# A transformer layer on eight cores: early fillers and VectorE's rounding copies moved, the leaky function given to ScalarE

### What is the reference?

```python
x = x + attention(mixture(x, cond_64))     # block 1 and 2
x = x + ffn(cond_attention(x, mask))       # block 3 and 4

# mixture: 8 experts, top 2, and a shared expert; the conditioning vector enters the router's logits
gp = leaky(einsum('th,ehm->etm', x, w_gate))          # leaky(v) = v if v >= 0 else 0.01 * v
up = einsum('th,ehm->etm', x, w_up)
y  = sum over the top 2 of weight * (gp * up) @ w_down  +  leaky(x @ sw_gate) * (x @ sw_up) @ sw_down

# attention: 16 heads of 8, softmax over the heads (axis=1), then w_proj and b_proj
# cond_attention: layer norm, q of 16 heads of 64, one shared k and v head, a null key, l2-normalised q and k,
#   a bias from a small network of relative positions (two layers of layer norm and silu), causal mask,
#   softmax, out @ Wout, layer norm
# ffn: twice: rmsnorm, router with top 2 of 8, swiglu (w1, w3: 128 x 256; w2: 256 x 128), residual
```

### Which lines change?

- Mixture: ScalarE applies the leaky function (Prelu, slope 0.01) as it copies the gates out of PSUM; VectorE's three leaky instructions go. `rel_center(0)` moves from before the gates to after the transposes of the weights, `rel_spread(0)` to after the mixture's last product, and the steps that follow them on the other engines move too. The fillers before the gates are 5, not 4.
- First attention: `wproj_c` is copied after the exponentials. Of `wout_center`'s eight products only four are made here, the other four in the conditioned attention's softmax; `wout_copy(1)` moves behind ScalarE's first exponential there. The position network's last product is four small ones instead of one with a four times wider operand. The products `bias_mm` stand in other places.
- VectorE makes all four `split_hi` in one go, instead of two there and one each before the keys and before the first scaling, and `mk` stands before `bias`.
- Fillers in the conditioned attention: 2 before `scores(0)` and 1 after it are new; of the 13 in the softmax 3 go.

```diff
-WARM = {"start": 7, "gates": 4}
+WARM = {"start": 7, "gates": 5}
@@ TensorE
-            pe.wait_ge(s["made"], 3)
-            rel_center(0)
             warm(WARM["gates"], 7)
...
-            rel_spread(0)
+            pe.wait_ge(s["made"], 3)
             pe.wait_ge(s["rt_w"], 1)
...
             mm.then_inc(s["spread_mm"], 1)
+            rel_center(0)
...
             mm.then_inc(s["yT_mm"], 1)
+            rel_spread(0)
...
-            wout_center(0, 6)
+            wout_center(0, 4)
+            pe.wait_ge(s["rel_pre"], 2)
+            pe.matmul(ps[:, 1, 0:CH], pair_at("last_row"), pair_at("b2"), start=True, stop=False)
             pe.wait_ge(s["rel_silu_late"], 1)
-            pe.matmul(ps[:, 1, 0:CH], rel_c[:].rearrange("p b k -> p (b k)"), main_at("rel_w2"), start=True, stop=False)
-            pe.matmul(ps[:, 1, 0:CH], pair_at("last_row"), pair_at("b2"), start=False, stop=True).then_inc(s["rel_h_mm"], 1)
+            for b in range(NB):
+                mm = pe.matmul(ps[b * SEQ:(b + 1) * SEQ, 1, 0:CH], rel_c[:], main_at("rel_w2"), start=False, stop=True)
+            mm.then_inc(s["rel_h_mm"], 1)
...
-            wout_center(6, HP)
-            pe.wait_ge(s["pT_b"], 2)
+            pe.wait_ge(s["rel_bd"], 1)
+            bias_mm(0, 3)
             pe.wait_ge(s["v_b"], 1)
...
             mm.then_inc(s["ob_mm"], 1)
-            pe.wait_ge(s["rel_bd"], 1)
-            bias_mm(0, 3)
+            bias_mm(3, 6)
...
             pe.matmul(ps[:, 3, 0:D], oT_b[:], wproj_c[:], start=False, stop=True).then_inc(s["xc_mm"], 1)
-            bias_mm(3, 6)
+            bias_mm(6, SEQ // NB).then_inc(s["bias_mm"], 1)
...
-            bias_mm(6, SEQ // NB).then_inc(s["bias_mm"], 1)
             pe.wait_ge(d["wq"], 16)
-            pe.wait_ge(s["wout_c"], 2)
+            pe.wait_ge(s["wout_c"], 1)
...
             query_squares(0)
+            pe.wait_ge(s["xc_read"], 1)
+            warm(2, 3)
             pe.wait_ge(s["kTb"], 2)
             pe.wait_ge(s["kTb_null"], 2)
-            pe.wait_ge(s["xc_read"], 1)
             scores(0)
+            warm(1, 3)
             pe.wait_ge(s["v_c"], 1)
             query_squares(1)
             scores(1)
...
-            pe.wait_ge(s["c_sub"], 1)
-            warm(2, 6)
+            wout_center(4, HP)
             pe.wait_ge(s["c_scaled"], 2)
-            warm(2, 6)
+            warm(1, 6)
             pe.wait_ge(s["c_biased"], 2)
             warm(2, 6)
...
             pe.wait_ge(s["c_sub"], 2)
             warm(2, 6)
+            pe.wait_ge(s["wout_c"], 2)
             values(0)
@@ ScalarE
+            def leaky(o, i):
+                return act.activation(o, i, ACT.Prelu, alpha=LEAKY_SLOPE)
...
-            rel_squares(0)
             for half in range(2):
                 act.wait_ge(s["gate_mm"], half + 1)
-                copy(gate_s[:, 2 * half:2 * half + 2, :].rearrange("p u t -> p (u t)"), ps[:, 4 + half, 0:2 * P]).then_inc(s["gate_s"], 1)
+                leaky(h_a[:, 2 * half:2 * half + 2, :].rearrange("p u t -> p (u t)"), ps[:, 4 + half, 0:2 * P]).then_inc(s["gate_s"], 1)
             act.wait_ge(s["gate_mm"], 3)
-            copy(gate_s[:, PAIRS, :], ps[:, 3, 0:P]).then_inc(s["gate_s"], 1)
-            rel_tanh(0)
+            leaky(gate_s[:], ps[:, 3, 0:P]).then_inc(s["gate_s"], 1)
+            rel_squares(0)
...
             copy(yT[:], ps[:, 0, 0:P]).then_inc(s["yT"], 1)
+            rel_tanh(0)
...
-            act.wait_ge(s["wc_mm"], 1)
-            copy(wproj_c[:], ps[:, 2, 0:D]).then_inc(s["wproj_c"], 1)
...
             act.preload_act_table_set(LOG_SET)
+            act.wait_ge(s["wc_mm"], 1)
+            copy(wproj_c[:], ps[:, 2, 0:D]).then_inc(s["wproj_c"], 1)
...
+            wout_copy(0)
...
             exponential(0)
+            wout_copy(1)
             split_hi(5)
             split_hi(6)
             exponential(1)
@@ GpSimd
-            pool.tensor_tensor(rel_c[:], rel_u[:].unsqueeze(1).broadcast_to([P, NB, SEQ]),
-                               rel_b[:].unsqueeze(1).broadcast_to([P, NB, SEQ]), ALU.add).then_inc(s["rel_silu_late"], 1)
+            pool.tensor_tensor(rel_c[:], rel_u[:], rel_b[:], ALU.add).then_inc(s["rel_silu_late"], 1)
@@ VectorE
-                dve.scalar_tensor_tensor(half_of(h_a, half), half_of(gate_s, half), 0.01, half_of(gate_s, half),
-                                         ALU.mult, ALU.max).then_inc(s["leaky"], 1)
-            dve.wait_ge(s["gate_s"], 3)
-            dve.scalar_tensor_tensor(gate_s[:, PAIRS, :], gate_s[:, PAIRS, :], 0.01, gate_s[:, PAIRS, :],
-                                     ALU.mult, ALU.max).then_inc(s["leaky"], 1)
-            rel_pre(0)
...
+            rel_pre(0)
             rel_silu(0)
...
-            split_hi(0)
-            split_hi(1)
+            for e in range(HIGH_DVE):
+                split_hi(e)
+
+            dve.wait_ge(s["ssk"], 1)
+            dve.wait_ge(s["k_floor"], 1)
+            dve.tensor_scalar(mk[:], ssk[:], k_floor[:], None, ALU.max).then_inc(s["k_square"], 1)
...
-            dve.wait_ge(s["ssk"], 1)
-            dve.wait_ge(s["k_floor"], 1)
-            dve.tensor_scalar(mk[:], ssk[:], k_floor[:], None, ALU.max).then_inc(s["k_square"], 1)
...
-            split_hi(2)
             dve.wait_ge(s["kdT_mm"], 1)
...
-            split_hi(3)
             scale(0)
```

More of the change, by code:

```diff
@@ L45 @@
 NEG = -1.0e30
+LEAKY_SLOPE = 0.01
 LN_EPS, RMS_EPS = 1e-5, 1e-6
@@ L144, in layer_kernel @@
         ones = nc.const_aps.tensor(1.0, (P, BANK), mybir.dt.bfloat16)
-        rel_a, rel_g, rel_b, rel_t, rel_c = *(sb(f"rel_{n}", [P, SEQ]) for n in "agbt"), sb("rel_c", [P, NB, SEQ])
+        rel_a, rel_g, rel_b, rel_t, rel_c = *(sb(f"rel_{n}", [P, SEQ]) for n in "agbt"), sb("rel_c", [P, SEQ])
         rel_u = sb("rel_u", [P, SEQ])
@@ L163, in layer_kernel @@
             ("kept", [E]), ("top", [1]), ("den", [1]), ("inv", [1]), ("w", [E]))} for i in range(1 + LOOPS)]
-        gate_s = sb("gate_s", [P, PAIRS + 1, P])
+        gate_s = sb("gate_s", [P, P])
         cond_sb = sb("cond_sb", [G, NB, SEQ])
@@ L212, in layer_kernel @@
         s = {n: sem(f"s_{n}") for n in (
-            "made tie cond leaky logits gate_mm up_mm rt_nmax rt_exp rt_w spread_mm gate_s h_w h_up rows_mm rows yT_mm yT "
+            "made tie cond logits gate_mm up_mm rt_nmax rt_exp rt_w spread_mm gate_s h_w h_up rows_mm rows yT_mm yT "
             "rel_in_mm rel_a rel_a_late rel_c_mm rel_ss rel_g rel_half rel_half_mm rel_pre rel_tanh rel_silu rel_silu_late rel_h_mm rel_bd "
@@ L219, in layer_kernel @@
             "null_ss kTb_zero kTb_null k_gain wc_mm wproj_c wout_c xT_b w13_hi w13_hi_dve w13_lo w13_lo_late "
-            "qk_mm vb_mm qT_b kj v_sb v_b sb_mm b_max b_sub b_exp b_sum b_inv b_prob pTb_mm pT_b ob_mm oT_b xcT_mm xc_mm xb_mm xb "
+            "qk_mm vb_mm qT_b kj v_sb v_b sb_mm b_max b_sub b_exp b_sum b_inv b_prob pTb_mm pT_b pT_b_high ob_mm oT_b xcT_mm xc_mm xb_mm xb "
             "xgT xc_read k_floor k_square inv_var rstd half_log kv_mm ssk rk kd kdT_mm kTb v_c qc_mm qT qT_high sq_q_low sq_q_high ssq_mm mq rq "
@@ L356, in _ @@
             pe.wait_ge(d["main"], 16)
-            pe.matmul(ps[:, 1, 0:SEQ], main_at("rel_w1"), rel_c[:, 0, :], start=True, stop=True).then_inc(s["rel_in_mm"], 1)
+            pe.matmul(ps[:, 1, 0:SEQ], main_at("rel_w1"), rel_c[:], start=True, stop=True).then_inc(s["rel_in_mm"], 1)
             pe.wait_ge(s["qT_b"], 1)
@@ L407, in _ @@
                     mm.then_inc(s["pTb_mm"], 1)
-            wout_center(6, HP)
-            pe.wait_ge(s["pT_b"], 2)
+            pe.wait_ge(s["rel_bd"], 1)
+            bias_mm(0, 3)
             pe.wait_ge(s["v_b"], 1)
-            for b in range(NB):
-                for g in range(AG):
+            for g in range(AG):
+                pe.wait_ge(s[("pT_b", "pT_b_high")[g // 2]], 1)
+                for b in range(NB):
                     mm = pe.matmul(ps[g * 32:(g + 1) * 32, 2, b * SEQ:(b + 1) * SEQ],
@@ L669, in _, with wout_copy @@
             act.preload_act_table_set(LOG_SET)
+            act.wait_ge(s["wc_mm"], 1)
+            copy(wproj_c[:], ps[:, 2, 0:D]).then_inc(s["wproj_c"], 1)
             act.wait_ge(s["pTb_mm"], 1)
             copy(pT_b[:, 0:2, :].rearrange("p g t -> p (g t)"), ps[:, 4, 0:2 * P]).then_inc(s["pT_b"], 1)
-            for c in range(2):
+            def wout_copy(c):
                 act.wait_ge(s["wc_mm"], c + 2)
                 copy(wout_c[:, 4 * c:4 * c + 4, :].rearrange("p c n -> p (c n)"), ps[:, 6 + c, :]).then_inc(s["wout_c"], 1)
+            wout_copy(0)
             act.wait_ge(s["xcT_mm"], 1)
@@ L916, in rel_silu @@
                 dve.wait_ge(s["rel_tanh"], n + 1)
-                dve.scalar_tensor_tensor(rel_c[:, 0, :], rel_t[:], 1.0, rel_b[:], ALU.add, ALU.mult).then_inc(s["rel_silu"], 1)
+                dve.scalar_tensor_tensor(rel_c[:], rel_t[:], 1.0, rel_b[:], ALU.add, ALU.mult).then_inc(s["rel_silu"], 1)
             dve.wait_ge(d["early"], 16)
@@ L929, in half_of @@
```

(16 more changed lines are left out.)

### Where does the old version spend its time?

One profiled execution on the slowest core, in us unless ns is written; L12 is line 12 of the kernel. 1 busy time (PEld: TensorE's weight loads), 2 busy tenths in 40 slices (PEclk: granted clock), 3 DMA queues, 4 the chain that ended last, 5 costly groups with the idle time before them and its releaser, 6 DMA issues.

```text
span 68.2 us, 1654 instructions; the slowest of 8 cores (65.5 to 68.2 us)
## 1 busy us (share of the span) xinstructions
PE 60.6 (89%) x628; PEld 46.1 (68%) x630; DVE 39.7 (58%) x128; ACT 34.0 (50%) x92; POOL 22.7 (33%) x51
## 2 busy tenths in 40 slices
PE   5999999979699999559899897999999799999960
PEld 2355689857588888446332466887899688789940
DVE  0017328525795535999990054779993067999420
ACT  5204042324875566398520459296952429695300
POOL 5430530035447818980798000660000050000000
PEclk9999999999999999995555999999999999999999
DMA  0888999999998100000000000000000000000001
GB/s 0 236 79 204 301 336 327 297 323 304 341 312 312 82 10 0 5 5 10 0 0 0 0 10 0 0 0 0 0 0 0 0 0 5 0 10 0 0 0 38
DMA packets 2172, 6.05 MB, mean 89 GB/s; under 512 B 370, under 2 KB 1140, under 8 KB 1780
## 3 DMA queue, kind: packets, MB, share of 16 engines
q1 hardware_dynamic: 2164, 5.94, 28.8%
HBM read 5.88 MB, written 0.07 MB: 87 GB/s over the span
## 4 chain that ended last, share of the span: by engine, by line
PE 82%; issue 4%; ACT 4%; DVE 4%; POOL 2%; ACTq 0%
PE ps L288 15%; PE ps L552 11%; PE ps L517 6%; PE ps L520 6%; PE ps L523 5%; PE ps L536 4%; PE ps L469 4%; PE ps L318 3%; PE ps L371 2%; PE ps L340 2%; PE ps L295 1%; PE ps L460 1%; PE ps L294 1%; PE ps L332 1%; PE ps L396 1%
## 5 line engine op out<-in xcount | busy, mean ns | idle before, releaser
L288 PE MATMUL ps<-const-bfloat16-1.0 128*128 128x512 bf16 x24 | 10.8, 613 | 1.2 <-PEq L1210 0.8
L737 ACT ACTIVATE tanh_f<-ps,st_half_t 128x256 f32<-128x256 f32 x16 | 7.1, 469 | 1.6 <-PE ps L523 1.0
L793 POOL TENSOR_TENSOR w_lo<-w_sb,w_hi 128x512 fp32r<-128x512 f32 x6 | 7.8, 1329 | 0.0
L288 PEld LDWEIGHTS ps<-const-bfloat16-1.0 128*128 128x128 bf16 x26 | 3.6, 148 | 5.9 <-issue 5.7
L517 PE MATMUL ps<-w_hi,nT_hi 128*128 128x512 f32 x16 | 6.7, 416 | 0.9 <-ACT nT_hi L619 0.9
L1132 DVE SCALAR_TENSOR_TENSOR h_f<-ps,rt_w,a_f 128x256 f32<-128x256 f32 x16 | 6.9, 473 | 0.0
L520 PE MATMUL ps<-w_lo,nT_hi 128*128 128x512 f32 x16 | 6.4, 402 | 0.0
L856 POOL TENSOR_TENSOR st_half_t<-st_ms,power 128x1 f32<-128x1 f32 x2 | 1.1, 550 | 15.4 <-DVE st_ms L1115 9.5
L523 PE MATMUL ps<-w_hi,nT_lo 128*128 128x512 f32 x16 | 5.9, 391 | 0.0
L1127 DVE SCALAR_TENSOR_TENSOR a_f<-tanh_f,ps 128x256 f32<-128x256 f32 x16 | 5.9, 410 | 0.0
L619 ACT ACTIVATE hT_f<-ps 128x512 f32<-128x512 f32 (+1 forms) x8 | 4.4, 544 | 2.6 <-PE ps L536 1.6
(11 more groups left out here) (224 smaller groups left out, 129.3 us busy)
## 6 DMA issues: line engine op xcount, KB each, us to landing
w_sb<-in_w SPq DMA_DIRECT2D x3, 1024.0 KB, 13.7
woutT_sb<-in_w_outT SPq DMA_DIRECT2D x1, 512.0 KB, 8.2
wq_sb<-in_w_q SPq DMA_DIRECT2D x1, 512.0 KB, 9.5
gates_sb<-in_gates SPq DMA_DIRECT2D x1, 320.0 KB, 2.8
ups_sb<-in_ups SPq DMA_DIRECT2D x1, 320.0 KB, 6.0
downs_sb<-in_downs SPq DMA_DIRECT2D x1, 320.0 KB, 6.1
wqkv_sb<-in_w_qkv SPq DMA_DIRECT2D x1, 192.0 KB, 6.3
att_sb<-in_att SPq DMA_DIRECT2D x1, 192.0 KB, 6.6
```

What stands on the lines that cost most here:

```text
L288: pe.matmul(ps[:, bank, :], ones[:, 0:P], ones, start=True, stop=True)
L737: act.activation(tanh_f[:, e, :], ps[:, GU_BANKS[e], 0:F], ACT.Tanh, scale=st[l]["half_t"][:]).then_inc(s["tanh_f"], 1)
L793: pool.tensor_tensor(w13_lo[:, e, :], w13_sb[:, e, :], w13_hi[:, e, :].bitcast(F32), ALU.subtract).then_inc(s["w13_lo"], 1)
```

### What were the times without the change?

| | before |
|---|---|
| measured times, median (range) of 3 | 69.84 us (69.42 to 69.85) |
| the profiled execution, its own time | 69.94 us |
| its span, slowest core (all cores) | 68.2 us (65.5 to 68.2) |
| TensorE busy, matmuls | 60.6 us, 89% |
| VectorE, ScalarE, GpSimd busy | 39.7, 34.0, 22.7 us |
| filler matmuls (L288) | 24 records, 10.8 us |
| chain of waits, share on TensorE | 82%, of it L288 15% |

### What did the forecast say?

TensorE was taken to bound the kernel nearly everywhere, in the conditioned attention's softmax with fillers. 3.8 us behind the softmax, 0.6 upstream and nothing for the mixture make 4.4, less 0.4 for gaps: 65.8 us, between 64.5 and 68.8.

### Faster or slower?

Run time went down by 7.9%.

The changed kernel takes 64.31 us (median of 4 runs, 64.05 to 65.33), against 69.81 us for the kernel before beside it: a ratio of 0.921, 95% interval 0.916 to 0.926, 5.5 us less. The profiled execution took 64.35 us, its slowest core 62.6 us.

The account below looks back on a forecast made before the run.

Parts of the forecast that it names:

- the main mechanism: Conditioned attention's softmax: fillers around the first scores and moved casts keep the clock at 1.00, so fillers stop delaying the values.
- the term for the mixture: Mixture: counted as nothing; gates start sooner, but VectorE's `kj` now stands behind the late position steps.
- what follows the softmax starts 3.8 us earlier: Behind the conditioned attention's softmax: the feed-forward part starts at 37.95 instead of 41.77 us, counted from 35.67 us.
- Upstream 0.6 us net: Before the softmax's end: two products leave the path, 0.5 us, the cast gives up to 1.2, ScalarE pays some back.
- 0.4 us off for gaps: Taken off the 4.4 us sum, for gaps that a fixed order opens anew; no place named.
- 1.1 (0.5 + 1.2 - 0.6): ScalarE's payback upstream, its copy waiting for TensorE before the second exponential: 0.5 and 1.2 us gained, 0.6 net.

### Why the prediction fell short

The prediction said 65.8 us, 4.0 us less than before, with a range from 64.5 to 68.8; the kernel takes 64.31 us, 5.5 less. The direction and the main mechanism were right. The step that failed is the term for the mixture, which the prediction put at nothing: a second gain of the same kind was there, of about 1.7 us.

The main cause of the outcome is that TensorE no longer works at half its rate, in two stretches. In the softmax: before, TensorE was busy for 1.37 of 3.00 us ahead of it, the granted clock then fell to 0.50 (1.2 GHz), and eleven fillers took 4.81 us and held up the values. With three fillers put into those gaps of the old kernel and nothing else changed, the clock stays at 1.00, twelve fillers take 2.73 us, and the kernel takes 66.84 us, 3.1 us less. The fillers are enough for it but not the only way: in the changed kernel, where VectorE's casts no longer hold up the keys, the clock stays in most cores even without the three fillers (in six of eight in the profiled execution). In the mixture: with the whole of that part of the change added to those three fillers the kernel takes 65.1 to 65.2 us, another 1.7 us less (1.1 us if two longer executions, each with one long core, are taken in).

Point by point:

- "The clock stays at 1.00, and what follows the softmax starts 3.8 us earlier." Right. From the end of the second half's transpose to the feed-forward part it took 41.77 - 35.67 = 6.10 us before and takes 35.99 - 33.52 = 2.47 us, 3.63 us less. Of the 0.19 us missing, 0.14 are the wait between the transpose and the second values. The three fillers alone, in the kernel before, bring this stretch to 2.91 us.
- "The mixture's changes I count as nothing." This is the step that failed. The first product behind the mixture (of the first attention's queries and keys) starts at 12.32 in place of 14.48 us on the slowest core, 2.16 us earlier. I had weighed the moved work (earlier gates against a later `kj`, the first attention's keys), and there the count was fair: the three cores that were early already in the kernel before start that product at 11.76 to 12.12 us, and the changed kernel's at 11.74 to 12.70. What the prediction passed over is that the fillers ahead of the gates took 0.43 us each, where they take 0.22 us at the full rate, although the windows give a granted clock of 1.00. It rested on the slowest core alone, while the cores together show both cases: in five of eight cores the four fillers behind the position network's two centring products took 1.71 us, in three 0.87 us. With only those two products put back among the fillers of the changed kernel, four cores of eight are late again (2.13 us for five fillers against 1.09), and the kernel takes 65.5 us in place of 64.3. Since the time is that of the slowest core, one late core in eight is enough. That the lighter path alone gives the gain is out: the early cores with the products back have spans of 60.8 to 61.1 us, not longer than the changed kernel's 61.1 to 62.6.
- "Upstream 0.6 us net, and 0.4 us off for gaps." On the slowest core the two came to nothing together: it is 2.16 us earlier at the mixture's end and 2.15 at the second transpose. The 0.6 us were sized fairly; the gap was larger. VectorE's keys no longer stand behind a cast of 1.22 us, the position network's products are 0.44 us shorter (1.09 in place of 1.53 us), and the second half's subtraction of the maximum starts 2.98 us earlier (30.18 in place of 33.16 us), 0.8 us more than the mixture gave. Then ScalarE's copy of the four moved products waits for TensorE until 29.95 us, and with the two roundings behind it holds the second exponential until 31.48 us, although its input is there at 30.62: 0.86 us given back, where the prediction's sum had 1.1 (0.5 + 1.2 - 0.6). What took the rest is a gap that was not there before: in the first attention's value products TensorE stands still for 0.74 us. In the five cores without such a stop the stretch from the mixture's end to the second transpose takes 20.3 to 20.4 us, in place of 21.2 to 21.4 before. The trace names no releaser, and the gap's cause was not tested. That a fixed order opens gaps anew came true; its size was too small by 0.3 us, since the core with the longest gap is the one that decides.
- The leaky function on ScalarE, which names the change, is not shown to matter: given back to VectorE, the kernel takes 64.7 us with an overlapping interval.

Both large terms on the slowest core come from one reading, how long a filler takes; the prediction made it in the softmax and not in the mixture.

The Trainium skill, "TensorE: Matmul & The Clock Gate", part 1, says that the throttled state is where the array begins, that activity releases it, and that the moment of release differs from run to run. The traces agree: in the kernels before and after, every core's first seven fillers take 3.14 to 3.15 us, 0.45 each, and the cores of one execution change over at different moments. In the kernel before, three cores run all four fillers ahead of the gates at the full rate, and five run all four at half of it.

### What carries over to other kernels?

Compare the length of one filler in every stage and every core with the shortest there is: the granted clock of a window can read 1.00 while TensorE runs at half its rate, and with eight cores the time is that of the unluckiest. Put fillers into the gap ahead of the stretch in which the clock falls, not behind it: there they run at half rate and, in a fixed list, stand in front of what is needed. Among the first fillers of the kernel keep other small products out; two of them cost 1.3 us here. Before a copy is put ahead of something urgent in such a list, see when its own input arrives: here one that waited 1.05 us for TensorE helped to hold up an exponential for 0.86 us.

### What did the runs show of the hardware?

- At the start TensorE runs at half its rate (0.43 to 0.45 us for 512 columns, 1.2 GHz) while the profile's granted clock says 1.00. In the five profiled executions without the centring products among the fillers, 40 cores, the change to 0.22 us came at 3.5 to 7 us in all. With the products among them, 5 of 8 cores (before), 5 of 8 (before with the three fillers) and 4 of 8 (changed, products back) changed only at 8.5 to 10.2 us, though the windows count TensorE busy throughout. None of these 24 cores changed between 5.2 and 8.5 us: where the centring products ran at half rate, 0.56 us each, so did every filler behind them. What it is in these products that makes the difference was not tested.
- The same work can hold or lose the clock: in the changed kernel without its three fillers, six cores were busy for 2.10 us from 24 to 27 us; two of them then fell to 0.50 and four stayed.
- In every profiled form of the changed kernel TensorE stands still in some cores, for up to 1.09 us, within the first attention's value products; with the changed kernel's order there it happened in 22 of 40 cores, and in none of the eight of the kernel before. The trace names no releaser. It is part of the differences of under 1 us between these kernels.
- A cast of 128 x 512 on VectorE took 1.22 and 0.65 us while GpSimd was subtracting, and 1.42 / 4 = 0.36 us where GpSimd was not. The Trainium skill, "GPSIMD Engine Reference", section "Specifications", says that GpSimd shares its interfaces to the on-chip memory with VectorE, and that there is contention with VectorE instructions in a 2-port mode or with two inputs from that memory. The longer casts beside GpSimd agree with this; whether the cast runs in such a mode no run here shows.
